# The forget gate's log ahead of the second scaling, and LoRA products ahead of the wait for the output banks

### What does this kernel compute?

```python
x = x + tanh(g_xattn) * mlstm(layernorm(x), ctx, ctx)   # log_f = log_sigmoid(fg); D = exp(cumsum(log_f) ...)
x = x + tanh(g_ffn)   * ffn(layernorm(x))
# ffn: for each of the K = 2 routes
h  = gelu(base1 + z1 @ B1_rf * SCALING)
u2 = einsum('nf,erf->ner', h, A2)                # the LoRA products of the second layer
y  = h @ W2.T + b2 + z2 @ B2_rf * SCALING        # z2: u2 masked by the chosen expert
res = res + w_topk[:, k:k + 1] * y
```

### What does the change do?

On VectorE, in step 6, `scaled(m, 1)` moves from ahead of the forget gate's log to behind it. On TensorE, for step 0 of the second layer (`second(n, 0)`), the LoRA products of the high part into U and those of the low part of `what` 1 go ahead of the two waits for `y_d`, and the products into Y follow; the other steps are as they were.

```diff
-                    if i == 6 and ok(m):
-                        scaled(m, 1)
                     if i == 6 and ok(p):
                         dve.wait_ge(gat_e.sem, gat_e.at(p, 2))
                         stt(gt[:, 3, :], gb[:, HB:], 0.0, gt[:, 2, :], ALU.min, ALU.subtract).then_inc(lf_d.sem, 1)
                     if i == 6 and ok(m):
+                        scaled(m, 1)
                         residual(m, 1)
...
-            def lora2(i, k, b, what, a):
+            def lora2(i, k, b, what, a, parts=("u", "y")):
...
-                last = mm(U[:, o:o + (2 - a) * R64], l, a2[:, f, 0:2 - a, :].rearrange("p a r -> p (a r)"),
-                          start=(what == 1 and i == 0 and k == 0 and b == 0 and a == 0))
-                if what == 0:
+                if "u" in parts:
+                    last = mm(U[:, o:o + (2 - a) * R64], l, a2[:, f, 0:2 - a, :].rearrange("p a r -> p (a r)"),
+                              start=(what == 1 and i == 0 and k == 0 and b == 0 and a == 0))
+                if what == 0 and "y" in parts:
...
                 pe.wait_ge(hi_a.sem, hi_a.at(n, 2 * i + 2))
-                for k in range(2):
-                    for b in range(2):
-                        if i == 0 and k == 0 and past(n - 1):
-                            pe.wait_ge(y_d.sem, y_d.at(n - 1, b + 1))
-                        lora2(i, k, b, 0, 0)
+                if i == 0:
+                    for k in range(2):
+                        for b in range(2):
+                            lora2(i, k, b, 0, 0, "u")
+                else:
+                    for k in range(2):
+                        for b in range(2):
+                            lora2(i, k, b, 0, 0)
                 pe.wait_ge(lo_d.sem, lo_d.at(n, 2 * i + 1))
                 for k in range(2):
                     for b in range(2):
                         lora2(i, k, b, 1, 1)
+                if i == 0:
+                    for k in range(2):
+                        for b in range(2):
+                            if k == 0 and past(n - 1):
+                                pe.wait_ge(y_d.sem, y_d.at(n - 1, b + 1))
+                            lora2(i, k, b, 0, 0, "y")
```

### Where does the old version spend its time?

How to read it: one execution, slowest core, us unless ns; L and a number is a source line. 1 busy time by engine, 2 the same in 40 slices (tenths; PEclk the granted TensorE clock), 3 DMA queues, 4 the chain that set the end, 5 groups by cost and what they waited for, 6 DMA issues and landing times.

```text
span 1194.9 us, 33196 instructions
## 1 busy us (share of the span) xinstructions
PE 1098.6 (92%) x12496; PEld 811.8 (68%) x12496; DVE 1011.3 (85%) x2018; ACT 815.8 (68%) x1816; POOL 316.0 (26%) x231
## 2 busy tenths in 40 slices
PE   2239999999999999999999999999999999999997
PEld 1126777777777777777777776767777676767764
DVE  5787988889898988989898898989889898988754
ACT  3658676767768767775867777586777768677442
POOL 2323231412323231232323123232313223221200
PEclk9999999999999999999999999999999999999999
DMA  6832040312104030310303131030303103020000
GB/s 230 302 94 85 19 143 20 113 46 91 50 18 140 18 123 35 105 36 18 140 18 123 35 106 44 17 132 18 123 35 106 53 22 119 0 90 19 1 19 18
DMA packets 42773, 87.41 MB, mean 73 GB/s; under 512 B 6256, under 2 KB 15088, under 8 KB 42096
## 3 DMA queue, kind: packets, MB, share of 16 engines
q1 hardware_dynamic: 42736, 86.91, 21.4%
HBM read 78.25 MB, written 8.65 MB: 73 GB/s over the span
## 4 chain that ended last, share of the span: by engine, by line
PE 50%; DVE 28%; issue 10%; ACT 8%; DMA 2%; POOL 1%; SPq 0%; DVEq 0%; ACTq 0%; POOLq 0%
PE hid L900 23%; PE y L900 16%; PE u_lora L900 4%; PE ring L900 4%; DVE hid L593 3%; DVE hid L595 3%; ACT gv_h L446 2%; ACT hid L424 2%; PE gates_av L900 2%; DVE x L667 2%; DVE uc L659 2%; DVE st L648 2%; DVE qT_l L856 2%; DVE gv_l L605 2%; DVE gv_l L602 2%
## 5 line engine op out<-in xcount | busy, mean ns | idle before, releaser
L900 PE MATMUL hid<-xT_h,w_h 128*128 128x256 f16 x1024 | 280.0, 273 | 2.6 <-ACT hid L424 0.9
L900 PE MATMUL hid<-xT_h,w_l 128*128 128x256 f16 x1024 | 279.6, 273 | 0.0
L900 PE MATMUL hid<-xT_l,w_h 128*128 128x256 f16 x1024 | 279.6, 273 | 0.0
L424 ACT ACTIVATE hid<-hid,b1s 128x256 f32<-128x256 f32 x512 | 205.9, 475 | 65.2 <-DVE gv_l L605 39.6
L900 PE MATMUL y<-w_l,gv_h 128*128 128x512 f16 x512 | 194.0, 379 | 0.0
L900 PE MATMUL y<-w_h,gv_h 128*128 128x512 f16 x512 | 194.0, 379 | 0.0
L900 PE MATMUL u_lora<-a,gv_h 128*128 128x128 f16 x1024 | 150.5, 220 | 11.5 <-DVE xoo L759 6.7
L466 ACT ACTIVATE decay<-decay,acol 128x128 f32<-128x128 f32 x512 | 154.3, 386 | 6.4 <-DMA decay<-mscr 6.2
L444 ACT ACTIVATE gv_h<-hid 128x512 f16<-128x512 f32 x128 | 80.1, 625 | 109.5 <-DVE hid L593 109.4
L900 PE MATMUL y<-w_h,gv_l 128*128 128x512 f16 x512 | 149.2, 380 | 0.0
L404 POOL TENSOR_TENSOR st<-st,mhalf 128x16 f32<-128x16 f32 x32 | 102.4, 3199 | 158.8 <-DVE st L650 158.8
(11 more groups left out here) (187 smaller groups left out, 2426.1 us busy)
## 6 DMA issues: line engine op xcount, KB each, us to landing
decay<-mscr SPq DMA_DIRECT2D x64, 512.0 KB, 5.5
xin<-in_x SPq DMA_DIRECT2D x16, 512.0 KB, 3.4
kin<-in_ctx_T SPq DMA_DIRECT2D x16, 512.0 KB, 8.7
vin<-in_ctx_tok SPq DMA_DIRECT2D x16, 512.0 KB, 3.4
xres<-in_x SPq DMA_DIRECT2D x16, 512.0 KB, 8.0
out<-xoo SPq DMA_DIRECT2D x16, 512.0 KB, 2.8
hid<-in_w1t SPq DMA_DIRECT2D x2, 1024.0 KB, 10.0
xoo<-in_w2t SPq DMA_DIRECT2D x2, 1024.0 KB, 10.1
```

The lines of the kernel that those rows point to most:

```text
L424: act.activation(hid[:, int(second), i % 2, k * T:(k + 1) * T], H[i % 2][:, k * T:(k + 1) * T], ACT.Gelu_apprx_tanh, bias=b1s[:, 2 * i + k ...
L900: return pe.matmul(out_, l, r, start=start, stop=stop, skip_group_check=True)
```

### What were the times without the change?

| what | value |
|---|---|
| time, median of 3 runs | 1197.13 us (1196.6 to 1199.78) |
| the profiled execution | 1196.63 us, its span 1194.9 us |
| TensorE busy | 1098.6 us, 92% |
| VectorE busy | 1011.3 us, 85% |
| ScalarE busy | 815.8 us, 68% |
| chain that ended last | PE 50%, DVE 28%, issue 10%, ACT 8% |
| one loop turn (503.0 to 571.3 us) | 68.3 us; PE 67.05, DVE 60.81, ACT 49.14 us busy |

### Did it help?

The edit hardly moved the run time (-0.3%).

The kernel with both parts took 1193.97 us (median of 8, 1192.88 to 1194.98), that of before 1197.2 us in the same set (median of 8): a ratio of 0.997, 95% interval 0.9959 to 0.9981, so 2.3 to 4.9 us faster. The profiled execution took 1194.49 us, its span is 1192.8 us, against 1196.63 and 1194.9 us before.

What follows compares the result with a forecast made beforehand. It took the chain of waits to run through TensorE in the loop's first half and VectorE from 541 to 569 us. 4.3 us less and 2 more made about 2.3 us faster: 1194.8 us, range 1191.0 to 1198.0.

Steps and rivals of the forecast that it cites:

- The products gain what used to follow the release of the second output bank: Second layer's step 0, TensorE: three wide and four narrow products run before VectorE frees the bank; 15 x 0.3, about 4.3 us less.
- TensorE's wait for the log is worth nothing: Forget gate's log: TensorE's 0.4 us a pair, 10.9 us over the run, nearly all goes; TensorE waits longer later, none counts.
- The chain runs through VectorE without a break from 541 to 569 us: Second half of the loop: VectorE sets the pace from the last scores to step 7's end, where TensorE waits for hi.
- The log costs its own 0.10 us, and the gap between the scaling and the residual stands open at 0.12 us: VectorE, step 6: log ahead of scaling costs 0.10 us and leaves its old gap open; 0.1 to 0.2 us, times 14, about 2 us.
- The move costs nothing outside the loop: Log's move on VectorE: cost counted only as 0.1 to 0.2 us times 14, with no term for work before the loop.
- A turn takes 68.3 us: Steady loop: one pair of sequences takes 68.3 us, with TensorE busy for about 67 of them.

### Why was the prediction right, and the terms that were off?

The main cause of the measured gain is the reordered LoRA products of step 0. Alone they took the kernel from 1196.72 to 1193.02 us and a turn of the loop from 69.30 to 69.03 us. Moving the forget gate's log alone made it slower, 1199.43 us, with a turn of 69.41 us. By the turn the two add up: -0.27 + 0.115 is -0.15 us, and with both the turn was 0.17 us shorter. The medians are too coarse to show it: -3.7 (2.4 to 5.4 faster) and +2.7 (1.2 to 3.6 slower) make -1.0 us, and both together measured -3.2 (2.3 to 4.9 faster).

- *The products gain what used to follow the release of the second output bank, 0.3 us a turn, 4.3 us in all.* Right. Three wide and four narrow products, 0.06 and 0.03 us each, came out from behind that release, and what follows it in step 0 took 2.28 us in place of 2.57. Measured with the products alone: 0.27 us a turn, times 15 is 4.0 us, and 3.7 us in the medians. The gain reached the end because VectorE waits for TensorE's last scores at the start of its own stretch. That wait went from 0.7 to 0.4 us in a turn. What is left of it should bound what more could be gained in TensorE's stretch; no run tested that. VectorE's waits from 520 to 590 us, before:

```profile
DVE Ct L617 <- PE ring L900: 0.7, 1, 0.7
```

  With the products alone:

```profile
DVE Ct L617 <- PE ring L900: 0.4, 1, 0.4
```

- *TensorE's wait for the log is worth nothing, though it is 10.9 us over the run and nearly all of it goes.* The first half is right for the loop, and shown in two ways; the size was wrong. 5.1 of the 10.9 us are two waits before the loop, which stayed; in the loop there were 5.8 us, 0.4 us in each of 14 turns. With the log moved alone, the wait left the loop and the time rose by 2.7 us. With that wait filled by other TensorE work and VectorE untouched, the time stayed at 1196.98 against 1196.72 us (ratio 0.9991 to 1.001), where about 5.6 us would have been gained had it counted. In each case TensorE came early to the end of the turn and waited there for ScalarE's hi activation, at the end of VectorE's stretch: these waits grew from 4.0 us over the run to 11.2 and 7.5 us.
- *The chain runs through VectorE without a break from 541 to 569 us.* Not quite: of these 27.3 us, 3.8 us are four operations of ScalarE (0.64 us each) and two of GpSimd (0.45 and 0.74 us). The log stands on the chain all the same, so its time counts.
- *The log costs its own 0.10 us, and the gap between the scaling and the residual stands open at 0.12 us, so 0.1 to 0.2 us a turn.* The sum was near, the second half of the step was wrong. The residual starts 0.72 us behind the scaling with the log between them and without it, so the gap that the log leaves empty adds nothing; the cost is the log's own place, 0.115 us a turn with the log moved alone, 1.6 us in 14 turns. The gap of the first half, from which the estimate was taken, holds one more wait of VectorE's queue (for the reload of x, line 666).
- *The move costs nothing outside the loop.* The prediction counted only turns, and missed a part. In the filling turn ahead of the loop, the log now waits 0.56 us for ScalarE:

```profile
78.23 0.19 DVE L861 SCALAR_TENSOR_TENSOR gt<-gb,gt 128x32 f32<-128x32 f32 x1 [0.56 <-ACT gt L568]
```

  Before, the scaling filled that wait; now it stands behind it. From the first scaling to the normalized output it was 7.91 us (75.53 to 83.44) before and 8.63 us (75.18 to 83.81) after: 0.7 us, once. With 1.6 us of the loop the log costs 2.3 us, near the 2 us forecast; moved alone it cost 2.7 us in the medians. How much of the 0.7 us reaches the end is not shown by itself: the first output store came 0.65 us later with both parts and 1.3 us later with the log moved alone (174.51 us before), but with TensorE's wait for the log filled, which gains nothing in a turn, it moved by 0.5 us the other way.
- *A turn takes 68.3 us.* It takes 69.30 us; the window that was read was 1 us short. Nothing in the sum hung on it.

The sum by the measured terms, -4.0 + 2.3, is -1.7 us; the two profiled executions differ by 2.1 us in span, and the medians by 3.2 us, with an interval that begins at 2.3 us. About 1 us of the gain is thus not traced to either part. The terms as measured make less than the forecast 2.3 us, and the kernel gained more; that the forecast came out between the two is in part luck. Single executions of one kernel differ by 2 us and more, so the 1 us may be no more than their spread. In the profiled ones, 0.5 us of the 2.1 lies behind the output store of the last turn (118.8 us to the end of the span, against 119.3 before), and with the products alone that part was not shorter (119.7 us).

On the choice of the wait: the Trainium skill ("Perfetto Trace Analysis", "Optimization Strategy") says to look for the gaps of the most contended engine within the regime in question, and that the engine can change with the regime. The traces agree: TensorE is busy 92% of the span, and of its two gaps of about 0.4 us a turn the one in its own stretch came with 0.27 us of gain, the one in VectorE's stretch with none.

On a small operation: the Trainium skill ("VectorE: DVE Perf Modes", "The DRAIN you can't avoid") reports a chain of eight copies that took the same time with a semaphore after each as with one after the last. In the traces here a wait for the operation before does cost time, and they decide: behind an operation of 0.68 us the next one started 0.60 us later where it did not wait for it and 0.72 us later where it did. In that difference the log, which takes 0.10 us, was free.

### What carries over to other kernels?

Before filling or shortening a wait of the busiest engine, follow the chain past it to the next point where that engine meets another: if it waits there again, for work that the earlier wait does not hold up, filling the earlier wait gains nothing. On the engine that does set the pace, look for a place between two operations of which the second waits for the first: here a small operation was free there, and cost its own place ahead of both. Work that follows a late release and does not need it can go ahead of it, and what it is worth is the time of that work, not the idle time shown.

### What did the runs show of the hardware?

VectorE's small log (128x32) cost 0.10 us of VectorE's order when it stood ahead of an operation that it had nothing to do with, though its own duration is 0.18 us, and nothing between two dependent ones. Eight wide LoRA products that ran as a group on TensorE took 0.46 us (519.52 to 519.98 us), 0.06 us each, as they do between larger products (521.17 to 521.24 us in the kernel before). So putting the small products apart from the large ones cost nothing that shows: three wide and four narrow ones are 0.30 us by these rows, and with the products alone a turn gained 0.27 us.
